# A graph-attention and expert kernel: half columns of the hidden sort as two VectorE instructions

### Which function is being tuned?

```python
def _gat_dir(x, src, dst, W, a_src, a_dst, b):
    h = (x @ W).reshape(N, H, C)
    es = jnp.sum(h * a_src, axis=-1)
    ed = jnp.sum(h * a_dst, axis=-1)
    e = jax.nn.leaky_relu(es[src] + ed[dst], SLOPE)
    emax = jax.ops.segment_max(e, dst, num_segments=N)
    p = jnp.exp(e - emax[dst])
    denom = jax.ops.segment_sum(p, dst, num_segments=N)
    alpha = p / denom[dst]
    out = jax.ops.segment_sum(alpha[:, :, None] * h[src], dst, num_segments=N)
    return out.reshape(N, H * C) + b
...
out_s2d = _gat_dir(x, src, dst, W1, a_src1, a_dst1, b1)
out_d2s = _gat_dir(x, dst, src, W2, a_src2, a_dst2, b2)
return (1.0 - ALPHA) * out_s2d + ALPHA * out_d2s
```

### What does the change do?

In `sort_some` each half column is issued as one instruction for the left 1,024 keys and one for the right 1,024 keys, each with 512 elements out. Columns whose pairs or frames span the two halves of the array stay whole. The semaphore is raised by the last instruction of the half column.

```diff
-                        exchange(v, k.keys[1 - at][:], k.keys[at][:], bit, first, lean, (part,)).then_inc(compared, 1)
+                        wide = WIDTH if bit == WIDE_BITS - 1 or lean and bit == WIDE_BITS - 2 else WIDTH // 2
+                        for c in range(0, WIDTH, wide):
+                            last = exchange(v, k.keys[1 - at][:, c:c + wide], k.keys[at][:, c:c + wide], bit, first, lean,
+                                            (part,))
+                        last.then_inc(compared, 1)
```

### What does the profiler show before the change?

One profiled execution on the slowest core, in us unless ns is written; L12 is line 12 of the kernel. 1 busy time (PEld: TensorE's weight loads), 2 busy tenths in 40 slices (PEclk: granted clock), 3 DMA queues, 4 the chain that ended last, 5 costly groups with the idle time before them and its releaser, 6 DMA issues. The chain is left out here.

```text
span 6141.7 us, 101200 instructions
## 1 busy us (share of the span) xinstructions
PE 4262.2 (69%) x18159; PEld 3173.6 (52%) x18160; DVE 3858.3 (63%) x8485; ACT 2825.0 (46%) x8453; POOL 3322.2 (54%) x3437
## 2 busy tenths in 40 slices
PE   0113677777777777777777777777777245999990
PEld 0113455555555555555555555555555142888880
DVE  9996688887777787776666666666666781000002
ACT  8211355555555555555555555555555111333330
POOL 0000377777777777777777777777777405000006
PEclk9656788888888888888888888888888655999995
DMA  2002334333433333334333333333333203555554
GB/s 106 0 0 77 97 107 108 107 107 106 107 104 102 105 104 103 104 101 108 106 107 107 107 107 107 106 106 107 107 107 107 71 5 114 184 188 186 180 182 127
DMA packets 296704, 655.51 MB, mean 107 GB/s; under 512 B 59736, under 2 KB 163998, under 8 KB 295448
## 3 DMA queue, kind: packets, MB, share of 16 engines
q0 software_dynamic: 164544, 456.15, 27.4%
q1 hardware_dynamic: 131928, 196.72, 9.5%
HBM read 590.99 MB, written 61.65 MB: 106 GB/s over the span
## 5 line engine op out<-in xcount | busy, mean ns | idle before, releaser
L829 POOL DMA_INDIRECT edges_rows<-h_table,edges_idx x3232 | 3087.7, 955 | 1042.1 <-issue 803.7
L940 PE MATMUL edges_sums<-edges_rows,edges_hot 128*128 128x260 f32 x6464 | 2130.4, 486 | 3.7 <-DVE all_acc L1012 1.4
L1012 DVE TENSOR_TENSOR all_acc<-all_acc,edges_sums 128x260 f32 x3232 | 1367.7, 423 | 682.9 <-issue 531.9
L940 PEld LDWEIGHTS edges_sums<-edges_rows,edges_hot 128*128 128x128 f32 x6464 | 1459.5, 237 | 277.7 <-DVE all_acc L1012 3.6
L857 ACT ACTIVATE edges_away<-all_row_bf,all_less_target 128x128 bf16<-128x128 bf16 x3232 | 1019.8, 386 | 0.0
L911 PE MATMUL edges_found<-all_pieces,edges_hot_t 128*128 x3232 | 581.4, 185 | 618.2 <-issue 331.3
L849 ACT ACTIVATE edges_rows<-edges_z_edge 128x16 f32<-128x16 f32 x808 | 174.3, 216 | 1786.0 <-DVE edges_z_edge L971 1783.9
L978 DVE TENSOR_TENSOR edges_rows<-edges_rows,edges_weight 128x1024 f32<-128x1024 f32 x808 | 980.1, 1213 | 3.2 <-ACT edges_weight L852 0.3
L911 PEld LDWEIGHTS edges_found<-all_pieces,edges_hot_t 128*128 128x128 bf16 x3232 | 311.1, 97 | 991.1 <-issue 980.5
L901 PE MATMUL edges_turned_hot<-all_ident,edges_hot 128*128 128x128 f32 x3232 | 584.8, 311 | 304.1 <-ACT edges_hot_t L845 260.9
L178 DVE TENSOR_TENSOR all_keys<-all_keys 128x1024 f32<-128x1024 f32 (+2 forms) x744 | 736.5, 1020 | 12.6 <-ACT all_keys L868 6.6
(11 more groups left out here) (198 smaller groups left out, 2754.0 us busy)
## 6 DMA issues: line engine op xcount, KB each, us to landing
ffn_w<-in_L_ffn_W SPq DMA_DIRECT2D x112, 1024.0 KB, 7.3
edges_rows<-h_table,edges_idx POOLq DMA_INDIRECT x3232
slot_rows<-sort_zeros SPq DMA_DIRECT2D x8, 1792.0 KB, 22.6
ffn_xs<-slot_rows SPq DMA_DIRECT2D x56, 256.0 KB, 2.8
result_rows<-all_acc SPq DMA_DIRECT2D x56, 256.0 KB, 2.5
h_table<-all_acc SPq DMA_DIRECT2D x14, 910.0 KB, 5.5
mix_u_all<-in_x SPq DMA_DIRECT2D x1, 6144.0 KB, 20.7
all_acc<-in_x SPq DMA_DIRECT2D x6, 896.0 KB, 11.1
```

The source lines that it names most:

```text
L829: nc.gpsimd.indirect_dma_start(out=rows[:, u, j, :], out_offset=None, in_=table, in_offset=bass.IndirectOffsetOnAxis(ap=idx[:, u, j:j + 1] ...
L940: nc.tensor.matmul(sums[j][:], hot[:, u % R, j, :], rows[:, u, j, :], start=True, stop=True).then_inc(summed, 1)
L1012: v.tensor_tensor(a, a, sums[j][:], ALU.add).then_inc(added, 1)
```

### How long did it take before?

| | us |
|---|---|
| median of 3 runs | 6150.94 (6150.33 to 6151.69) |
| profiled execution, its own time | 6143.52 |
| its span | 6141.7 |
| TensorE matmul busy | 4262.2 (69%) |
| VectorE busy | 3858.3 (63%) |
| GpSimd busy | 3322.2 (54%) |
| ScalarE busy | 2825.0 (46%) |

### Did it help?

The kernel needs nearly the same time, 0.43% more.

The changed kernel takes 6175.99 us, the median of 5 runs (6170.79 to 6184.34), against 6150.94 us; the ratio is 1.0043, 95% interval 1.0029 to 1.0058. It is 25.05 us slower. The profiled execution has a span of 6174.2 us against 6141.7; it is a little further from its partner than the medians are, so the profiles serve here for where the time goes, and the medians for how much.

What follows compares the result with a forecast made beforehand. The prediction took VectorE's in-order stream as the bound until the sort ends: 352 more instructions x 65 ns = 23 us, with nothing given back and perhaps 1 us hidden, for 6173 us, range 6157 to 6190.

Steps and rivals of the forecast that it cites:

- The price of one instruction, 65 ns, read from the kernel before: Each added VectorE compare in the sort: some 150 ns fixed, about 90 overlapped, 50 to 70 remain, 65 ns used.
- VectorE's stream is the bound until the sort ends: While keys are sorted under the first direction's edge sums, VectorE's in-order stream bounds; all 23 us lie on it.
- VectorE waits 0.6 us for gathered rows, so the rows are always there first, and the ring of eight row buffers is what stops GpSimd: Under the sort: 0.6 us waited in 1,600 us; full row buffers hold GpSimd to 5.17 us a step against 4.99.
- Nothing is given back by shorter compares: Split columns in the sort: no wait inside a column is shortened, both halves standing side by side in one step.
- The strongest way to not slower, the ring takes up most of the 23 us: GpSimd only loosely held under the sort, VectorE catching up afterwards: about 6155 us; chance of within 0.2% 0.2.

### Why was the prediction right, and which step of it was not?

The forecast was 23 us more, 6173 us in all; measured were 25.05 us more, 6175.99 us. The main cause: the split adds 352 instructions to VectorE's in-order stream, each lengthens it by about 66 ns, and under the sort this stream sets the pace. 352 x 66 ns = 23.2 us of the 25.05 us measured; the 1.8 us left are within the spread of the runs.

- *The price of one instruction, 65 ns, read from the kernel before.* The size was right, 66 ns in the trace, but the working doesn't give it. A pass of 12,544 elements in 13,218 ns was read as 1.054 ns an element, which counts the fixed part of that pass as elements. Then 1,024 elements are 1,079 ns, and of the 1,130 ns from a compare to the next instruction 51 ns are left; 65 was taken out of "50 to 70" without a reason, and that it came so near is luck. The same rows, subtracted, do give it: (13,218 - 1,228) / (12,544 - 1,024) = 1.041 ns an element, 1,066 ns for 1,024, and 64 ns left, as an estimate. With 51 ns the sum would have been 18 us. Four ways to add such instructions gave nearly the same from the times: the change 71 ns for each, pieces of half that size 72 ns (73.02 us for 1,016), one-element minima behind the compare 72 ns (25.43 us for 352), the same minima at the end of the step 75 ns (26.25 us). One-element memsets, which read no tile and lengthened the stream by 9 ns each, cost 6.11 us for 352. So the price holds for this kind of instruction; a price for any instruction would have been wrong. The Trainium skill's page "Vector Engine (DVE) Microarchitecture Reference", section "Measured stream behaviour on trn2", gives about 75 ns per instruction after queue overlap for built-in operations issued back to back, measured on integer data unless it says otherwise. The traces here come near it with 66 ns for a minimum or a compare, and the memset's 9 ns is far from it.
- *VectorE's stream is the bound until the sort ends.* It was right in its effect: 352 instructions of 66 ns cost 25 to 27 us, with the split and without it, ahead of the sums or behind them, and VectorE waited for rows no more than 1.3 us in 1,600. It was not the bound in every step, though. A step with one whole half column takes VectorE 4.96 us, a little less than GpSimd's 5.0 us, so between its longer steps VectorE catches up until its compare starts together with a gather. In the kernel before, 81 of 308 such compares started within 0.02 us of a gather and took about 1.25 us in place of 1.22, some 3 us in all (81 x 0.03, an estimate).
- *VectorE waits 0.6 us for gathered rows, so the rows are always there first, and the ring of eight row buffers is what stops GpSimd.* This step was wrong for the first part of the sort. The rows were there first, but only just: around the 100th step of the kernel before, the last gather of a step ended 2.6 to 2.9 us before VectorE used its rows, around the 200th 14 to 24 us. From 760 to 1360 us the time between two gathers is the same before and after (305 and 304 ns), so no full ring stops GpSimd there; the gathers themselves get longer, 951 to 967 ns on the mean, which is 66 ns over the four of a step. One of the four starts while the compare runs, and it can't end sooner than 0.82 us after the compare. The timeline of the changed kernel in this stretch (the rows of GpSimd and of the compares alone):

```profile
1042.81 0.95 POOL L829 DMA_INDIRECT edges_rows<-h_table,edges_idx  x1 [0.30 <-PE edges_sums L940]
1042.94 1.28 DVE L178 TENSOR_TENSOR all_keys<-all_keys 128x512 f32<-128x512 f32 x2
1044.07 0.97 POOL L829 DMA_INDIRECT edges_rows<-h_table,edges_idx  x1 [0.30 <-issue]
1045.34 0.95 POOL L829 DMA_INDIRECT edges_rows<-h_table,edges_idx  x1 [0.30 <-issue]
```

  The first gather, which starts ahead of the compare, is not held. The second ends at 1045.04 us, 0.82 us after the second half's end at 1044.22. So GpSimd's beat follows VectorE's step without the ring. From 1660 to 2260 us the ring does it in the main: the gathers are as long as before, and the time between them grows from 328 to 352 ns. Of the gaps over 0.32 us there, 14 before and 20 after, seven and ten end when TensorE's sums free a buffer, and three and five with ScalarE's copy of the list of indices, which is likewise made eight steps ahead; for the others, four and five, the trace shows nothing that ended them. The sum did not hang on this step: either way GpSimd follows VectorE's step, and the same 66 ns are passed on.
- *Nothing is given back by shorter compares.* It was right as a sum, and not as a general rule: equal numbers of one-element minima without any split cost 25.43 and 26.25 us, so shorter compares earned nothing here that can be measured. But a split can earn something. With half of the weighing left out in the first 404 steps, VectorE had room and waited for rows (257 us from 700 to 2300 us with whole half columns), a gather started right behind the start of most compares and was held, and the kernel took 6302.78 us with whole half columns and 6188.83 us with split ones.
- *The strongest way to not slower, the ring takes up most of the 23 us.* It did not happen: with 1,016 more instructions in place of 352 the price was still 72 ns for each, so nothing can be seen to have been absorbed.

### What carries over to other kernels?

Where an in-order engine sets the pace, price each further instruction by what it adds to the distances from start to start in the rows, for its own kind (66 ns for a compare, 9 ns for a memset here), and multiply by the count. Freed time on such an engine need not be a gain: half the weighing left out made this kernel 162 us slower, because gathers then started under the compares and were held. An engine that is held inside an instruction shows it in the mean duration, and not in its idle time, so read both before saying what stops it.

### What did the hardware show that was not expected?

An indirect gather of GpSimd that starts while VectorE runs a compare of two SBUF tiles is held, and ends about 0.82 us after the compare: 1.98 us in place of 0.95 behind a whole half column, 1.46 us when the compare is cut in two. It was so for all 180 gathers of the changed kernel that started more than 0.05 us behind the start of a compare and more than 0.15 us ahead of its end, and for all 226 of the run with half the weighing and whole half columns. Gathers that started in the first 0.02 us of a compare were not held (17 in the kernel before, all at 0.95 us); there the compare is the longer one, as in the kernel before:

```profile
1553.90 0.95 POOL L829 DMA_INDIRECT edges_rows<-h_table,edges_idx  x1 [0.30 <-issue]
1553.90 1.25 DVE L178 TENSOR_TENSOR all_keys<-all_keys 128x1024 f32<-128x1024 f32 x1
```

Gathers that started while VectorE was weighing, with one input in SBUF and one in PSUM, were not held either: of 160 in the kernel before none took over 1.0 us. The hold is seen in the times; what resource is held no run here shows. The Trainium skill's page "SBUF — State Buffer", section "Who interferes with whom", says that a VectorE instruction with two SBUF inputs contends with a GpSimd instruction that reads SBUF, and calls the ports that they share an exclusive lock. The trace agrees for a gather that comes second, with 1.98 us against 0.95, if the read is that of the gather's list of indices, which no run here singles out. It doesn't show a lock held through the whole gather: 157 compares of the kernel before started over 0.06 us behind the start of a gather that was still under way, and their median is 1.22 us.

GpSimd's own beat, four gathers of 0.95 us with 0.30 us ahead of each, is 5.0 us a step, and VectorE's step with one whole half column is 4.96 us in the timeline. With the two so near each other, leaving out about half a microsecond of VectorE's step was enough to make the kernel 2.6% slower.
